# A graph-attention layer on one core: joined k and v gather, and a softmax with a running maximum over batches of five 256-edge steps

### What is the reference?

```python
q = (h @ Wq).reshape(n, H, DK)
k = (h @ Wk).reshape(n, H, DK)
v = (h @ Wv).reshape(n, H, DK)
e = jnp.einsum('ehd,ehd->eh', k[src], q[dst]) / np.sqrt(DK).astype(np.float32)
m = jax.ops.segment_max(e, dst, num_segments=n)
ex = jnp.exp(e - m[dst])
z = jax.ops.segment_sum(ex, dst, num_segments=n)
attn = ex / z[dst]
a = jax.ops.segment_sum(attn[:, :, None] * v[src], dst, num_segments=n)
a = a.reshape(n, DM)
o = a @ Wo
x = _layernorm(h + o, ln1_g, ln1_b)
f = jax.nn.relu(x @ W1 + b1) @ W2 + b2
return _layernorm(x + f, ln2_g, ln2_b)
```

### What was edited?

The k and v rows of a node lie side by side in one table, so one gather brings both (a row of 1,032 float32). A step is 256 edges, two gathers, and there are 440 steps. The score stage, the segment softmax and the weight stage become one loop: step s is scored while step u = s - 8 is weighted and summed. The softmax runs with a running maximum over batches of five steps (80 rows of head and half step, 128 edges long), with a carry row from batch to batch and a rescaling of the block that is open between two batches; a factor per step keeps or clears the block before the sum is added. The product k*q is written over the k rows in the ring, and the weighted v over the v rows. GpSimd weights four heads, ScalarE three, VectorE one. All of v is now computed in stage one. The loops of stage one and of the edge steps are unrolled into straight code; the finish stage keeps its loop, and folds its bias and gains at its own start.

```diff
-UN = 16
-STEPS = 2 * UN * -(-(-(-EDGES // P) + BLOCKS - 1) // (2 * UN))
-RING = 8
...
+TE = 2 * P
+TILES = 8 * -(-EDGES // (8 * TE))
+STEPS = TILES + BLOCKS - 1
...
+ROW = W + D
+
+G = 5
+BATCHES = STEPS // G
+J = 2 * G
+ROWS = HEADS * J
+LAG = G + 3
+LEAD = 4
+LANES, UNITS = 8, 5
+KEEP_K = LANES // 2
+KEEP_V = LANES * (UNITS - 2) // 2
+GS = 2 * LANES
...
+SUM_DVE = 4
+W_DVE, W_ACT = 1, 3
...
-    k_tab = dram("k_tab", (BLOCKS * P, D), f32)
-    v_tab = dram("v_tab", (RL * P, W), f32)
+    kv_tab = dram("kv_tab", (BLOCKS * P, ROW), f32)
...
+                    for ps, w, arrived, copied, done in ((ps_v, wv, s_wv, (s_kvout, 2 * (t - 1)), s_vps),
+                                                         (ps_k, wk, s_wk, (s_kvout, 2 * (t - 1)), s_kps),
+                                                         (ps_q, wq, s_wq, (s_qout, t - 1), s_qps)):
...
+        def k_at(s):
+            l, o = (2 * s) % LANES, (2 * s) // LANES % (UNITS - 1)
+            return lanes[:, l:l + 2, (o + 1) * W:(o + 1) * W + D]
+
+        def v_at(s):
+            l, o = (2 * s) % LANES, (2 * s) // LANES % (UNITS - 1)
+            return lanes[:, l:l + 2, o * W:(o + 1) * W].rearrange("p a (h d) -> p a h d", h=HEADS)
+
+        def row_at(n):
+            l, o = n % LANES, n // LANES % (UNITS - 1)
+            return lanes[:, l, o * W:o * W + ROW]
...
+        LAST = STEPS + LAG + 1
+
+        def stage(it, after):
+
+            b = it - after
+            return b // G - 1 if b >= G and b % G == 0 and b // G <= BATCHES else None
...
+                def gathers(s):
+                    for n in (2 * s, 2 * s + 1):
+                        b = n // J
+                        if n % J == 0:
+                            wait(pool, s_idx[b % 3], 16 * (b // 3 + 1))
+                        wait(pool, s_redd, s - KEEP_K + 1)
+                        wait(pool, s_reda, s - KEEP_K + 1)
+                        wait(pool, s_pv, s - KEEP_V + 1)
+                        pool.indirect_dma_start(out=row_at(n), out_offset=None, in_=kv_tab,
+                                                in_offset=bass.IndirectOffsetOnAxis(ap=idx[:, b % 3, n % J:n % J + 1], axis=0),
+                                                bounds_check=bound, oob_is_err=False).then_inc(s_g[n % GS], 16)
+
+                for s in range(LEAD):
+                    gathers(s)
+                for it in range(STEPS + LAG):
+                    u = it - LAG
+                    if u >= 0:
+                        j = 2 * u % J
+                        wait(pool, s_wts, u // G + 1)
+                        vp = v_at(u)[:, :, W_DVE + W_ACT:HEADS, :]
+                        wp = wts[:, u // G % 2, :].rearrange("p (h j) -> p j h", h=HEADS)[:, j:j + 2, W_DVE + W_ACT:HEADS]
+                        nc.gpsimd.tensor_tensor(vp, vp, wp.unsqueeze(3).to_broadcast([P, 2, HEADS - W_DVE - W_ACT, DZ]),
+                                                ALU.mult).then_inc(s_wp, 1)
+                    if it + LEAD < STEPS:
+                        gathers(it + LEAD)
...
+                for it in range(STEPS + LAG):
+                    s, u = it, it - LAG
+                    b = stage(it, 1)
+                    if b is not None:
+                        wait(pe, s_ends, 2 * b + 2)
+                        wait(pe, s_wts, b)
+                        nc.tensor.transpose(ps_w[0:1, 0:ROWS], Fm[0:ROWS, P - 1:P], ident[0:ROWS, 0:ROWS])
+                        nc.tensor.transpose(ps_w[0:1, P - 1:P - 1 + ROWS], Bm[0:ROWS, 0:1], ident[0:ROWS, 0:ROWS]).then_inc(s_endT, 1)
+                    if s < STEPS:
+                        if s % 8 == 0:
+                            blk = load8(pe, regs, blk_steps, s)
+                        wait(pe, s_oh, s // 2 + 1)
+                        wait(pe, s_mul, s - 1)
+                        for n in range(2):
+                            ins = nc.tensor.matmul(ps_qx[:, s % 2, n, :], oh[:, s // 2 % 2, 2 * (s % 2) + n, :],
+                                                   q_blk[:, ds(blk[s % 8], 1), 0:D].rearrange("p a w -> p (a w)"),
+                                                   start=True, stop=True)
+                        ins.then_inc(s_qx, 1)
+                    b = stage(it, 0)
+                    if b is not None:
+                        wait(pe, s_redd, G * (b + 1))
+                        wait(pe, s_reda, G * (b + 1))
+                        wait(pe, s_resc, b)
+                        nc.tensor.transpose(ps_m[0:ROWS, 0:P], est[:, b % 2].rearrange("p h j -> p (h j)"), ident[:]).then_inc(s_eT, 1)
+                    b = stage(it, 1)
+                    if b is not None:
+                        wait(pe, s_carry, 2 * b + 2)
+                        for n in range(2):
+                            ins = nc.tensor.matmul(ps_m[0:ROWS, cc_at + n:cc_at + n + 1],
+                                                   carry[0:1, n].rearrange("a h j -> a (h j)"),
+                                                   one[0:1, 0:1], start=True, stop=True)
+                        ins.then_inc(s_cc, 1)
+                    b = stage(it, 2)
+                    if b is not None:
+                        wait(pe, s_w, b + 1)
+                        wait(pe, s_cin, b + 1)
+                        nc.tensor.transpose(ps_w[:, wt_at:wt_at + ROWS], Wt[0:ROWS, :], ident[0:ROWS, 0:ROWS]).then_inc(s_wT, 1)
+                    b = stage(it, 3)
+                    if b is not None:
+                        wait(pe, s_sel, 2 * b + 2)
+                        nc.tensor.matmul(ps_m[:, f_at:f_at + HEADS], Am[0:ROWS, :], selF[0:ROWS, :],
+                                         start=True, stop=True).then_inc(s_F, 1)
+                    if u >= 0:
+                        wait(pe, s_oht, u + 1)
+                        wait(pe, s_wd, u + 1)
+                        wait(pe, s_wa, u + 1)
+                        wait(pe, s_wp, u + 1)
+                        wait(pe, s_acc, u)
+                        vv = v_at(u)
+                        for i in range(2):
+                            for n in range(2):
+                                ins = nc.tensor.matmul(ps_a[:, n, 0:W // 2], oht[:, u % 2, i, :],
+                                                       vv[:, i, 4 * n:4 * n + 4, :].rearrange("p h d -> p (h d)"),
+                                                       start=(i == 0), stop=(i == 1))
+                        ins.then_inc(s_pv, 1)
...
+                for it in range(STEPS + LAG):
+                    s, u = it, it - LAG
+                    b = stage(it, 2)
+                    if b is not None:
+                        wait(act, s_Y, b + 1)
+                        wait(act, s_wT, b)
+                        nc.scalar.activation(Wt[0:ROWS, :], Fm[0:ROWS, :], ACT.Exp, scale=SCALE).then_inc(s_w, 1)
+                        wait(act, s_df, b + 1)
+                        wait(act, s_sel, 2 * b)
+                        nc.scalar.activation(m0[0:ROWS, 2:3], m0[0:ROWS, 1:2], ACT.Exp, scale=SCALE).then_inc(s_fe, 1)
+                    if u >= 0:
+                        j = 2 * u % J
+                        wait(act, s_wts, u // G + 1)
+                        vv = v_at(u)
+                        for i in range(2):
+                            for h in range(W_DVE, W_DVE + W_ACT):
+                                ins = nc.scalar.activation(vv[:, i, h, :], vv[:, i, h, :], ACT.Copy,
+                                                           scale=wts[:, u // G % 2, h * J + j + i:h * J + j + i + 1])
+                        ins.then_inc(s_wa, 1)
+                    if b is not None:
+                        wait(act, s_wT, b + 1)
+                        wait(act, s_wd, G * (b - 1))
+                        wait(act, s_wp, G * (b - 1))
+                        wait(act, s_wa, G * (b - 1))
+                        nc.scalar.activation(wts[:, b % 2, :], ps_w[:, wt_at:wt_at + ROWS], ACT.Copy).then_inc(s_wts, 1)
+                    if s < STEPS:
+                        j = 2 * s % J
+                        wait(act, s_eT, s // G - 1)
+                        kk = k_at(s)
+                        for i in range(2):
+                            for h in range(SUM_DVE, HEADS):
+                                prod = kk[:, i, h * DK:(h + 1) * DK]
+                                ins = nc.scalar.activation(prod, prod, ACT.Copy, accum_out=est[:, s // G % 2, h, j + i:j + i + 1])
+                        ins.then_inc(s_reda, 1)
...
+                def product(s):
+                    wait(dve, s_qx, s + 1)
+                    for n in (2 * s, 2 * s + 1):
+                        wait(dve, s_g[n % GS], 16 * (n // GS + 1))
+                    v.tensor_tensor(k_at(s), ps_qx[:, s % 2], k_at(s), ALU.mult).then_inc(s_mul, 1)
+
+                def sums(s):
+                    j = 2 * s % J
+                    wait(dve, s_mul, s + 1)
+                    wait(dve, s_eT, s // G - 1)
```

(212 more changed lines are left out.)

703 lines of the change are left out of this document (232 added, 471 removed).

### What does the profiler show before the change?

One profiled execution on the slowest core, in us unless ns is written; L12 is line 12 of the kernel. 1 busy time (PEld: TensorE's weight loads), 2 busy tenths in 40 slices (PEclk: granted clock), 3 DMA queues, 4 the chain that ended last, 5 costly groups with the idle time before them and its releaser, 6 DMA issues. The chain is left out here.

```text
span 3125.9 us, 55685 instructions
## 1 busy us (share of the span) xinstructions
PE 2630.0 (84%) x8099; PEld 1367.5 (44%) x8100; DVE 2335.2 (75%) x4568; ACT 2075.3 (66%) x10708; POOL 2026.1 (65%) x1887
## 2 busy tenths in 40 slices
PE   9899988888888988888267788777788778899997
PEld 4344433333333333333145555555555555555554
DVE  2000278888888887887888888888888888799997
ACT  1111378877777877877378888878887888544444
POOL 1000277777777777776777777777777777465565
PEclk9999999999999999999589999999999999999999
DMA  4222377777777777777246677666776767333222
GB/s 144 67 75 80 117 240 233 234 243 228 237 238 237 230 242 233 230 241 217 69 130 184 186 193 195 187 180 188 194 194 185 188 187 195 113 93 96 94 92 79
DMA packets 221183, 546.00 MB, mean 175 GB/s; under 512 B 59724, under 2 KB 59724, under 8 KB 220715
## 3 DMA queue, kind: packets, MB, share of 16 engines
q0 software_dynamic: 133568, 415.79, 47.0%
q1 hardware_dynamic: 87531, 129.47, 13.1%
HBM read 529.62 MB, written 39.95 MB: 182 GB/s over the span
## 5 line engine op out<-in xcount | busy, mean ns | idle before, releaser
L405 POOL DMA_INDIRECT ring<-k_tab,idx x832 | 851.6, 1024 | 589.7 <-POOLq L179 336.6
L548 POOL DMA_INDIRECT ring<-v_tab,idx x832 | 891.9, 1072 | 273.1 <-issue 151.1
L786 PE MATMUL ps_a<-prod,oh 128*128 128x260 f32 x3328 | 876.3, 406 | 223.9 <-DVE R L804 203.0
L756 ACT ACTIVATE prod<-ring,oh 128x65 f32<-128x65 f32 x3328 | 880.3, 340 | 207.1 <-DMA ring<-v_tab,idx 140.5
L492 ACT ACTIVATE prod<-prod 128x64 f32<-128x64 f32 x3328 | 808.5, 245 | 235.0 <-DVE prod L457 229.2
L422 PE MATMUL ps_qx<-R,oh 128*128 x1664 | 827.8, 620 | 137.1 <-DVE prod L457 130.0
L786 PEld LDWEIGHTS ps_a<-prod,oh 128*128 128x128 f32 x3328 | 577.7, 193 | 519.1 <-issue 287.8
L457 DVE TENSOR_TENSOR prod<-ps_qx,ring 128x512 f32<-128x512 f32 x832 | 572.5, 688 | 213.1 <-PE ps_qx L422 95.8
L492 ACT ACTIVATION_READ_ACCUMULATOR prod<-prod 128x1 f32 x3328 | 628.8, 189 | 0.0
L804 DVE TENSOR_TENSOR R<-R,ps_a 128x520 f32 x832 | 575.2, 691 | 49.5 <-PE ps_a L786 38.3
L422 PEld LDWEIGHTS ps_qx<-R,oh 128*128 128x128 f32 x1664 | 300.2, 193 | 626.1 <-issue 624.7
(11 more groups left out here) (126 smaller groups left out, 1895.5 us busy)
## 6 DMA issues: line engine op xcount, KB each, us to landing
loc<-loc_d SPq DMA_DIRECT2D x106, 256.0 KB, 5.3
xt<-in_xt SPq DMA_DIRECT2D x101, 256.0 KB, 3.8
ring<-in_x SPq DMA_DIRECT2D x98, 256.0 KB, 2.7
v_tab<-vout SPq DMA_DIRECT2D x52, 260.0 KB
ring<-k_tab,idx POOLq DMA_INDIRECT x832, 3.9
ring<-v_tab,idx POOLq DMA_INDIRECT x832, 3.8
k_tab<-prod SPq DMA_DIRECT2D x49, 256.0 KB, 2.1
out<-ring SPq DMA_DIRECT2D x48, 256.0 KB, 2.9
```

Of the source, the lines that this page charges most:

```text
L405: pool.indirect_dma_start(out=ring[:, u % RING, 0:D], out_offset=None, in_=k_tab, in_offset=bass.IndirectOffsetOnAxis(ap=idx[:, par, u:u + ...
L548: pool.indirect_dma_start(out=ring[:, j % RING, :], out_offset=None, in_=v_tab, in_offset=bass.IndirectOffsetOnAxis(ap=idx[:, par, j:j + 1 ...
L756: ins = nc.scalar.activation(prod[:, j % 4, h * DZ:(h + 1) * DZ], ring[:, j % 8, h * DZ:(h + 1) * DZ], ACT.Copy, scale=exl[:, par, h * RUN ...
L786: ins = nc.tensor.matmul(ps_a[:, j % 2, n, 0:W // 2], oht[:, j % 8, :], prod[:, j % 4, n * W // 2:(n + 1) * W // 2], start=True, stop=True)
```

### How fast was the old version?

| what | value |
|---|---|
| time, median of 3 runs | 3127.84 us (3123.14 to 3127.86) |
| span of the profiled execution, taken beside those runs | 3125.9 us |
| PE busy | 2630.0 us (84%) |
| DVE busy | 2335.2 us (75%) |
| ACT busy | 2075.3 us (66%) |
| POOL busy | 2026.1 us (65%) |
| gathers (queue q0) | 415.79 MB |

### What happened to the run time?

Slower: a run takes 29.2% more time than it did.

The changed kernel takes 4039.67 us (median of 4 runs, 4033.17 to 4043.04), against 3125.49 us of the kernel before on the same chip: the ratio is 1.2925, with a 95% interval of 1.2901 to 1.2949. It is slower by 914 us.

A forecast was written before the change was run, and what follows sets the result against it. The prediction took TensorE to bound stage one and finish, and a ring through GpSimd's gathers the edge loop: 555 + 2,464 (440 steps) + 40 (ramp, late weights, folding) + 446 (finish) = 3,505 us; range 3,180 to 3,740 us.

The forecast's parts named there:

- 2,464 + 40 us: Edge steps: 440 steps of the joined loop come to 2,464 us; ramp, late weights and folding add an estimated 40 us.
- Slower, by about 375 us: Whole kernel: predicted to take 3,500 us, slower than the kernel before, with a chance of 0.77 for slower.
- Stage one grows to 555 us: Stage one: v's products move in with nothing hiding them, half of 347 us more for one weight matrix, about 555 us.
- The loop of the ring: Edge steps: gathers, GpSimd's weighting, sum, spreading of q, product and score sums form a chain, 11.1 us for two steps.
- That only the score sums hold a gather: Edge steps: a gather waits for the score sums of four steps earlier; no other wait named, no size of its own.
- Batch scans, their waits and cheaper gather issue cancel out: Edge steps: VectorE's small scans and waits may add some tenths; cheaper gather issue in straight code may take as much away.
- The other side: Edge steps: less tight ring, loop at VectorE's or TensorE's need, 4.6 us a step, kernel about 3,065 us; chance faster 0.2.

### Why was the prediction wrong?

The main cause of the slowdown is that in the joined loop GpSimd issues its gathers four steps ahead. They then wait for work of the iteration that is running, and the weighting that the next sum needs stands behind them in GpSimd's queue. With the gathers issued three steps ahead, and nothing else changed, the kernel took 3212.5 us instead of 4039.7: 827 of the 914 us come from there. A gather waits for score sums and for a sum by destination. With three steps ahead, and one of these two waits alone made as tight as in the change, the kernel took 3895.0 us (score sums) and 3999.8 us (sum by destination).

The predicted sum was 3,505 us, 535 us too low. The edge steps (from the first spreading of q to the first output projection) were set 577 us too low, at 2,464 + 40 us, and took 3081.3. Stage one was set 30 us too high, the finish stage 13 us (446 us, which stands in no row; it took 432.9, and 432.2 before).

- **Slower, by about 375 us.** The direction was right; the size was less than half of the measured 914 us, and 4039.7 us lies outside the range of 3,180 to 3,740 us.
- **Stage one grows to 555 us, since v's products are not hidden there.** Right in kind: the first spreading of q came at 525.4 us instead of 367.7. The growth is 158 us where 185 were predicted. TensorE is busy there for 511 us instead of 344, so the third product costs about 166 us, and its idle time in the stage fell from 23 to 15 us. The prediction's own working, half of 347 us on top of 370, gives 544; 555 is one and a half times 370.
- **The loop of the ring goes through the score sums, over two iterations, 5.6 us a step.** This is the step that failed, in two ways. The first is its size. The loop exists: with only the score sums' wait as tight as in the change, the kernel took 3895.0 us, and its edge steps 2,934 us or 6.67 us a step. But its terms were too small. One passage took 13.14 us for two steps, against a predicted 11.1. The sum by destination and the spreading of q took 5.4 us together instead of 4.1: before them TensorE had stood idle for 3.85 us, and the granted clock, 1.00 until then, was 0.62 during the sum and 0.74 during the spreading. The handovers (from the end of one instruction to the start of the one that waits for it) were left out: 0.26 us from GpSimd's weighting to the sum by destination and 0.75 us before the gathers. The gathers were set too long, 2.35 us and not 2.6, and so was GpSimd's weighting, 1.07 us and not 1.3; product and score sums came as predicted, within 0.12 us.
- **That only the score sums hold a gather.** This is the second way. The same place in the code also waits for the sum by destination of the running iteration, and the prediction did not follow that wait. It closes a loop of a single iteration: weighting 1.07, handover 0.26, sum 1.99, handover 0.79, two gathers with their gap 2.35 us, 6.46 us in a step in which TensorE has its full clock. With only this wait tight the kernel took 3999.8 us, the edge steps 3,043 us or 6.92 us a step. That this loop alone holds the kernel, as I thought at first, was wrong as well: weighting step s - 7 instead of s - 8 opened it, and the kernel stayed at 4057.1 us.
- **Batch scans, their waits and cheaper gather issue cancel out.** The gap between two gathers stayed at 0.30 us in straight code, so nothing was taken away on that side; what the scans cost inside the loops no run takes alone.
- **The other side: about 4.6 us a step, 3,065 us in all, if the ring does not bind.** With the ring loosened, by gathers three steps ahead, VectorE binds, at 5.05 us a step, 977 of 1,000 us busy. The prediction gives no working for 4.6. VectorE's instructions of a step took 4.94 us there; without GpSimd's weighting (four heads then unweighted) they took 4.09 us, several of them about half as long, and the edge steps took 2,030 us, 4.61 us a step.

What is left of the slowdown with three steps ahead, 90 us, is the sum of a stage one that is 157 us longer, edge steps that are 76 us shorter (2,250 us against 2,326), and a finish that is 1 us longer, which makes 82 us in the profiled executions. So the joined edge steps, once the loops are open, win back about half of what moving v into stage one costs.

### What carries over to other kernels?

When one engine's queue holds both the refill of a ring and work on its contents, write down for each refill which iteration frees its place, and count how many iterations every way back to that refill spans; a loop of one iteration costs the sum of its members, however idle the engines are. Follow every wait of the refill, not the first one that binds: of two nearly equal loops, opening one brought 40 or 145 of the 827 us that opening both brought. Prefetching further ahead in a ring of fixed size is not always safer: here one step less gave 827 us.

### What did the runs show of the hardware?

**Two engines on SBUF at once.** VectorE's weighting of one head took 283 ns where GpSimd weighted nothing, and 732 ns on average with gathers three steps ahead, where it did; the one-hot 494 against 832 ns, the two scans 421 and 397 against 1,015 and 980 ns. The timeline of the run with gathers three steps ahead shows how:

```profile
2002.41 1.07 POOL L490 TENSOR_TENSOR ring<-ring,wts 128x520 f32<-128x520 f32 x1
...
2002.55 1.10 DVE L701 TENSOR_TENSOR ring<-ring,wts 128x130 f32<-128x130 f32 x1
...
2006.53 1.90 DVE L600 TENSOR_SCALAR oh<-locb,iota_col 128x512 f32<-128x512 bf16 x1
...
2007.06 1.07 POOL L490 TENSOR_TENSOR ring<-ring,wts 128x520 f32<-128x520 f32 x1
```

VectorE's weighting begins 0.14 us after GpSimd's and ends 0.17 us after it, as if it had waited for it to end. In this run the 212 of 440 such weightings that overlap one of GpSimd's took 1,212 ns on average, the others 279 ns. The one-hot even begins 0.53 us before GpSimd's weighting, and still ends 0.30 us after it. GpSimd's own took 1.07 us in the median and 1.33 us at most, so it is VectorE that is held up; the profile's times on GpSimd are rough, and which of the two had the ports first is not shown. The product, whose one input is PSUM, took 1,196 ns in the 104 cases where it overlapped GpSimd's weighting and 1,214 ns in the others, so it is not touched. The Trainium skill, SBUF — State Buffer, section "SBUF: two separate sides", states that VectorE and GpSimd share one pair of ports under an exclusive lock, and that VectorE needs it for instructions with two SBUF inputs or in a two-port mode. The trace agrees for VectorE's weighting and the scans, which have two SBUF inputs; under which case the one-hot falls no run shows.

**TensorE's clock in a loop that waits.** The granted clock from 1,500 to 2,500 us was 0.91 in the changed kernel, 1.00 with gathers three steps ahead, and 0.87 with gathers three steps ahead and the score sums' wait alone as tight as in the change. In the changed kernel the matmul instructions of the sum took 383 ns in the median and 775 ns at most, about twice as much, as at 1.2 instead of 2.4 GHz. The Trainium skill, TensorE: Matmul & The Clock Gate, section "Part 1: The HAM clock gate", states that an idle array falls to half its clock and activity releases it; the trace agrees: in the last of these runs the granted clock was 1.00 until TensorE stood idle for 3.85 us, and 0.62 in the sum behind that, which took 3.07 us, against 2.00 us for the next one without a wait before it. So such a wait costs twice: the idle time, and a slower piece of work behind it, which lies in the loop again.
